# Second pass of a three-pass graph and state-space kernel: two projections as fp16 products, and three pieces of work put at other places

### What does this kernel compute?

```python
x = x + gnn0(layernorm(x), adj)          # degree-normalised (adj + I) @ (x @ W.T + b)
x = x + mamba2(layernorm(x))             # below
x = x + gnn1(layernorm(x), x2, adj)      # adj @ x1 and adj @ x2, three-layer MLPs, merged
x = x + experts(layernorm(x))            # 8 experts, softmax gate

def mamba2(x):
    zxbcdt = x @ W_in                    # 128 -> 256 (z) + 256 + 64 + 64 (xBC) + 4 (dt)
    z, xBC, dt = split(zxbcdt)
    xBC = silu(causal_conv4(xBC))        # 4 taps along time
    xh, B, C = split(xBC)
    dt = softplus(dt + dt_bias)          # A_cum = cumsum(dt * -exp(A_log)) in chunks of 128
    Y = scan(xh, B, C, dt)               # per chunk: scores, states, outputs
    Y = rmsnorm((Y + xh * D) * silu(z)) * norm_w
    return (Y @ W_out) @ W_lin + b_lin
```

### Which lines change?

- `w_in`'s first 512 columns are split once, in the first pass, into fp16 halves `w16` that take the place of the fp32 ones.
- In each block of the second pass, ACT writes a fp16 copy of the turned, normalised `x` (`xt16[:, 0]`), and DVE the remainder (`xt16[:, 1]`), after strips 6 and 7 are split. Two of the three `xBC` projections and the four `z` projections become three fp16 products each; the projection to B and C and the one to dt stay fp32.
- Strips 0 and 1 of the second pass's block 1 are split at the end of block 0 and no longer within `iter1(1)`; in `iter1(1)` one strip and not two is split ahead of the layer norm's last step.
- In `iter1(NB)`, strips 12 and 13 of the third pass move from after the last chunk to the two places between its last products.
- The split of the experts' weights, two DVE instructions over 128 x 2048, moves from before the last block's chunks to the start of the third pass; TensorE waits for it inside the third pass's first block.

```diff
-EARLY = G - 4
+LATE = {12: G, 13: 12, 14: 13}
...
+        w_stage = wide[:, 3]
+        w16 = pc("w_in", 0, 2 * DI).bitcast(F16).rearrange("p (k d) -> p k d", k=2)
...
# TensorE, fill() of iter1
                     elif seam:
-                        for q in range(lo, min(hi, EARLY)):
-                            pe.wait_ge(p1["flo"], q // 2 + 1)
-                            adjacency(2, 0, q, q + 1, feat16, None)
+                        for at in range(lo, hi):
+                            q = LATE.get(at, at)
+                            if q < G - 2:
+                                pe.wait_ge(p1["flo"], q // 2 + 1)
+                                adjacency(2, 0, q, q + 1, feat16, None)
...
-                    for k, bk in ((2, b4), (0, b2), (1, b3)):
-                        mm(bk[:], pc("w_in", DI + k * P, DI + (k + 1) * P), xhat_t[:]).then_inc(p1["proj_ps"], 1)
+                    mm(b4[:], pc("w_in", DI + 2 * P, DI + 3 * P), xhat_t[:]).then_inc(p1["proj_ps"], 1)
+                    wait(pe, p1["xh_lo"], b)
+                    for k, bk in ((0, b2), (1, b3)):
+                        w = slice(DI + k * P, DI + (k + 1) * P)
+                        mm(bk[:], w16[:, 0, w], xt16[:, 0], start=True, stop=False)
+                        mm(bk[:], w16[:, 1, w], xt16[:, 0], start=False, stop=False)
+                        mm(bk[:], w16[:, 0, w], xt16[:, 1], start=False, stop=True).then_inc(p1["proj_ps"], 1)
...
-                        bk = (b6, b7)[c // 2]
-                        ins = mm(bk[:, c % 2 * DI:(c % 2 + 1) * DI], xhat_t[:, c * P:(c + 1) * P], pc("w_in", 0, DI))
+                        zp = (b6, b7)[c // 2][:, c % 2 * DI:(c % 2 + 1) * DI]
+                        t = slice(c * P, (c + 1) * P)
+                        mm(zp, xt16[:, 0, t], w16[:, 0, 0:DI], start=True, stop=False)
+                        mm(zp, xt16[:, 0, t], w16[:, 1, 0:DI], start=False, stop=False)
+                        ins = mm(zp, xt16[:, 1, t], w16[:, 0, 0:DI], start=False, stop=True)
...
+            pe.wait_ge(w_split, 3)
             iter1(1, True, True)
...
-            adjacency(2, 0, EARLY, G - 2, feat16, None)
             pe.wait_ge(p1["flo"], NB + 1)
...
-            pe.wait_ge(experts_loaded, 32)
-            pe.wait_ge(experts_split, 2)
-            pe.wait_ge(parts_set, 6)
...
# TensorE, iter2
                 fill(4)
+                if isinstance(b, int) and b == 1:
+                    pe.wait_ge(experts_loaded, 32)
+                    pe.wait_ge(experts_split, 2)
+                    pe.wait_ge(parts_set, 6)
                 turn2(a)
...
# ScalarE
             make_hi(act, 1, 0, 12, G)
+            make_hi(act, 1, 1, 0, 2)
...
                 if first:
-                    hi(0, AHEAD)
+                    hi(2, 4)
...
                 A(xhat_t[:], tr_ps[:], ACT.Copy).then_inc(p1["xt_sb"], 1)
+                A(xt16[:, 0], tr_ps[:], ACT.Copy).then_inc(p1["xh_hi"], 1)
                 if first:
-                    hi(AHEAD, 8)
+                    hi(4, 8)
...
# VectorE, prepare()
+                V.tensor_copy(w_stage, pc("w_in", 0, 2 * DI)).then_inc(w_split, 1)
+                dve.wait_ge(w_split, 1)
+                V.tensor_copy(w16[:, 0], w_stage).then_inc(w_split, 1)
+                dve.wait_ge(w_split, 2)
+                V.tensor_tensor(w16[:, 1], w_stage, w16[:, 0], ALU.subtract).then_inc(w_split, 1)
...
             V.memset(xbc[:, :, 0:TAPS - 1], 0.0).then_inc(p1["carry"], 1)
+            make_lo(dve, 1, 1, 0, 2)
...
# VectorE, iter1
                 if first:
-                    lo(0, 2)
+                    lo(2, 3)
                 else:
                     lo(AHEAD, 6)
                 norm_apply(n, lambda c: x[:, t0 + c, :], lambda c: xhat[:, c, :])
-                lo(2 if first else 6, 8)
+                lo(3 if first else 6, 8)
+                wait(dve, p1["xt_sb"], b)
+                wait(dve, p1["xh_hi"], b)
+                V.tensor_tensor(xt16[:, 1], xhat_t[:], xt16[:, 0], ALU.subtract).then_inc(p1["xh_lo"], 1)
                 wait(dve, p1["dtraw_ps"], b)
...
-                if isinstance(b, int) and b == NB:
-                    dve.wait_ge(experts_loaded, 32)
-                    V.tensor_copy(experts16[:, :, 0], experts_stage).then_inc(experts_split, 1)
-                    dve.wait_ge(experts_split, 1)
-                    V.tensor_tensor(experts16[:, :, 1], experts_stage, experts16[:, :, 0], ALU.subtract).then_inc(experts_split, 1)
-
...
# VectorE, ahead of the third pass
+            dve.wait_ge(experts_loaded, 32)
+            V.tensor_copy(experts16[:, :, 0], experts_stage).then_inc(experts_split, 1)
+            dve.wait_ge(experts_split, 1)
+            V.tensor_tensor(experts16[:, :, 1], experts_stage, experts16[:, :, 0], ALU.subtract).then_inc(experts_split, 1)
             dve.wait_ge(p1["xdd"], C * NB)
```

More of the change, by code:

```diff
@@ L211, in build @@
         parts_set = sem("parts_set")
+        w_split = sem("w_split")
         x_loaded = sem("x_loaded")
@@ L236, in build @@
                   "end_ps rowT_ps dec dece xT_ps xT rb_ps ee gt_ps m rest mid rows xdt xdd y_ps y0 y y2 ssq rv rms yT_ps yT o_ps "
-                  "x2 x1b st_ps stmul st fhi flo").split()
+                  "x2 x1b st_ps stmul st fhi flo xh_hi xh_lo").split()
         p1 = {n: sem("p1_" + n) for n in names1}
```

### What did one profiled run look like?

The page is one execution under the profiler, slowest core; times in us unless marked ns, Lnnn a source line. Parts: engine busy times, 40 slices in busy tenths (PEclk is TensorE's granted clock), DMA queues, the critical chain, the costliest instruction groups (busy, mean ns, idle before and its releaser), DMA issues.

```text
span 1077.4 us, 19022 instructions
## 1 busy us (share of the span) xinstructions
PE 1011.2 (94%) x5598; PEld 552.7 (51%) x5598; DVE 683.6 (63%) x1598; ACT 556.0 (52%) x853; POOL 255.5 (24%) x363
## 2 busy tenths in 40 slices
PE   3799999999878999999999999989999999999996
PEld 1334444444334656555555656554655556556564
DVE  5768878777445586868687876653544535445366
ACT  4566666666425364636374653422543635436266
POOL 0421222220120524353534434150001010010100
PEclk9989999999989999999999999989999999999999
DMA  9999999999689294959476673808465574655500
GB/s 373 416 417 396 394 398 387 394 392 388 255 333 399 111 335 171 357 173 360 178 299 235 233 291 138 308 24 275 129 237 180 179 254 134 231 185 176 186 1 20
DMA packets 75703, 278.52 MB, mean 259 GB/s; under 512 B 8464, under 2 KB 8464, under 8 KB 75280
## 3 DMA queue, kind: packets, MB, share of 16 engines
q1 hardware_dynamic: 74304, 270.57, 68.1%
q10 hardware_dynamic: 720, 5.38, 1.3%
q0 software_dynamic: 640, 2.10, 0.5%
HBM read 208.80 MB, written 69.21 MB: 258 GB/s over the span
## 4 chain that ended last, share of the span: by engine, by line
PE 51%; ACT 7%; issue 6%; DVE 4%; DMA 1%; POOL 1%; ACTq 0%; DVEq 0%; POOLq 0%; SPq 0%
PE b_ps L389 25%; PE acc_ps L389 22%; DMA ring<-adj_dram 1%; ACT wide L1042 1%; PE tr_ps L389 1%; DVE halves L326 1%; DVE union L1484 1%; PE b_ps L589 1%; ACT L958 1%; ACT L971 1%; ACT wide L968 1%; DVE x L1314 1%; PE b_ps L542 1%; ACT wide L958 1%; DVE stats L1083 1%
## 5 line engine op out<-in xcount | busy, mean ns | idle before, releaser
L326 DVE TENSOR_TENSOR halves<-ring,halves 128x1024 f16<-128x1024 f32 x128 | 151.6, 1218 | 53.3 <-ACT halves L318 52.9
L389 PE MATMUL acc_ps<-ring,feat 128*128 128x512 f16 x768 | 182.3, 381 | 1.4 <-ACT z_t L1012 1.0
L318 ACT ACTIVATE halves<-ring 128x1024 f16<-128x1024 f32 x128 | 130.4, 1049 | 49.0 <-DMA ring<-adj_dram 25.4
L389 PEld LDWEIGHTS acc_ps<-ring,feat 128*128 128x128 f16 x768 | 74.7, 99 | 87.0 <-issue 16.7
L389 PE MATMUL acc_ps<-halves,feat 128*128 128x512 f16 x384 | 92.2, 392 | 24.7 <-DVE halves L326 16.5
L389 PE MATMUL acc_ps<-halves,sup 128*128 128x512 f16 x384 | 95.9, 395 | 11.2 <-DVE halves L326 8.5
L326 DVE TENSOR_TENSOR union<-ring,union 128x1024 f16<-128x1024 f32 x64 | 87.2, 1381 | 27.8 <-ACT union L318 27.7
L389 PE MATMUL acc_ps<-union,feat 128*128 128x512 f16 x384 | 88.4, 379 | 0.8 <-DVE union L326 0.8
L389 PE MATMUL acc_ps<-ring,sup 128*128 128x512 f16 x384 | 89.0, 379 | 0.0
L389 PEld LDWEIGHTS b_ps<-par,wide 128*128 128x128 f32 x640 | 82.5, 191 | 12.4 <-issue 3.3
L1484 DVE TENSOR_TENSOR union<-wide,union 128x512 f16<-128x512 f32 x64 | 44.2, 691 | 68.9 <-ACT wide L1042 68.9
(11 more groups left out here) (210 smaller groups left out, 1645.4 us busy)
## 6 DMA issues: line engine op xcount, KB each, us to landing
ring<-adj_dram SPq DMA_DIRECT2D x192, 512.0 KB, 6.7
ring<-saved_halves SPq DMA_DIRECT2D x192, 512.0 KB, 4.9
saved_halves<-halves SPq DMA_DIRECT2D x96, 512.0 KB, 6.5
saved_halves<-union SPq DMA_DIRECT2D x32, 512.0 KB, 6.6
side<-x_dram SPq DMA_DIRECT2D x4, 512.0 KB, 6.3
out_dram<-x POOLq DMA_DIRECT2D x8, 256.0 KB, 4.1
x<-x_dram ACTq DMA_DIRECT2D x1, 1792.0 KB, 15.4
par<-par_dram ACTq DMA_DIRECT2D x1, 1666.5 KB, 10.2
```

Source lines behind the costliest of these rows:

```text
L318: nc.scalar.activation(buffer(ph, q)[:, 0], ring[:, q % SLOTS], ACT.Copy).then_inc(hi_done, 1)
L326: dve.tensor_tensor(buffer(ph, q)[:, 1], ring[:, q % SLOTS], buffer(ph, q)[:, 0], ALU.subtract).then_inc(lo_done, 1)
L389: return nc.tensor.matmul(o, l, r, start=start, stop=stop, **k)
```

### How fast was the old version?

| | before |
|---|---|
| time, median of 3 runs | 1079.76 us (1078.98 to 1081.38) |
| the profiled execution | 1079.35 us, span 1077.4 us |
| TensorE (PE) busy | 1011.2 us, 94% of the span |
| VectorE (DVE) busy | 683.6 us, 63% |
| ScalarE (ACT) busy | 556.0 us, 52% |
| GpSimd (POOL) busy | 255.5 us, 24% |
| HBM over the span | 258 GB/s |
| mean granted TensorE clock | 0.983 of full |
| DVE subtract to fp16, 128 x 512 | 691 ns |

### What was expected?

It took TensorE as nearly always busy in steady blocks, stopped by ACT's chain to `dece`, and block 1 as bound by transfers. Gains of 2.8, 4.2, about 1.0 and at most 0.2 us sum to 8.2: 1071.5 us, range 1066.5 to 1075.5.

### Did it help?

Run time went down by 0.85%.

| | before | after |
|---|---|---|
| time, median of the runs beside each other | 1079.37 us (4 runs) | 1070.32 us (1068.76 to 1072.0, 4 runs) |
| ratio, 95% interval | 1 | 0.9915, 0.9893 to 0.9938 |
| the profiled execution | 1079.35 us, span 1077.4 us | 1072.0 us, span 1070.2 us |
| TensorE busy | 1011.2 us | 1003.2 us |
| VectorE, ScalarE busy | 683.6, 556.0 us | 693.6, 560.4 us |

The change is faster by 9.05 us of median (by the interval 6.7 to 11.5 us). To see where the time went, five starts in the timeline are enough: the first `z_t` copy of the second pass, the first product with `barred` in block 1 (the first that needs ACT's `dece`), the second `z_t`, the eighth, and the first of the third pass.

What follows compares the result with a forecast made beforehand.

Steps and rivals of the forecast that it cites:

- Block 1 of the second pass: Second pass, block 1: splitting strips 0 and 1 earlier lets the stalled transfer queue run on, gaining 4.2 us.
- Two projections in fp16: Six steady blocks, second pass: two fp16 projections bring ACT's chain forward 0.47 us per block, 2.8 us in all.
- DVE's subtract: Steady blocks: ACT copy and one DVE subtract (0.69 us) make the remainder ready near 437.8, before the fp32 projection ends.
- z in fp16: Steady blocks: products fall from 1.72 to about 1.30 us, but the 0.42 us saved only lengthens the wait for `dece`.
- The split of `w_in`: First pass: its three DVE instructions were counted as costing nothing.
- The seam: Last block: about 1.0 us from moving the experts' weight split and the projection's 0.47; strips 12 and 13, at most 0.2.
- The sum: Whole kernel: all gains together 8.2 us, giving 1071.5 us.

### Why was the prediction right?

The time was forecast at 1071.5 us, 8.2 us below the time before; it came out at 1070.32 us, and 1071.34 us in a second set of runs. The main cause is the early split of two strips, through the transfer queue. The kernel before with that part alone took 1073.05 us against 1079.3 us, ratio 0.9939 (0.9926 to 0.9951), so some 6.6 us of the 8 to 9; with that part alone taken out of the changed kernel, the ratio rose from 0.9915 and 0.9925 to 0.9962, which puts it at 4 to 5 us. That is half of the gain or more.

**Block 1 of the second pass, forecast 4.2 us: right, and the mechanism is shown.** The queue issues in order, and its next entry was a store of strip 0, which DVE had not split. It stood still for 11 us (308.65 to 319.66 us), the transfers ran dry (4 GB/s from 316 to 320 us, 370 after the change), and later strips came late for everything. With the two strips split a block sooner, the store went out at 315.28 us, and the stretch up to the block's chunks fell from 35.91 to 30.98 us. When the strips were kept ready but the queue was held until 320.74 us (it had gone on at 319.66 before), the stretch took 36.24 us again. So it was not TensorE's idle time of 4.26 us in front of the two strips. Nor was it the granted clock of 0.50 behind that idle time: with the early split and all projections in fp32 the clock fell to 0.50 as well, and the stretch took 31.20 us. That transfers bound the rest of the stretch fits the rows, with 416 to 422 GB/s from 332 to 344 us before and 419 to 421 from 328 to 344 after, but no run changed their rate. Of the 4.93 us, 0.23 were lost in the chunks, and the block began 0.52 us later than before, its first copy standing, in this profile, behind ACT's split of those strips: 4.18 us net. That this meets the 4.2 so closely is luck: the late start also contains the cost of the split of `w_in` told below, and over the kernels with the early split and a free queue the stretch took 30.83 to 31.39 us.

**Two projections in fp16, forecast 0.47 us in each of six blocks: right in kind, too large.** A steady block became shorter by 0.38 us (49.45 to 49.07), and the six by 1.92 us together, not 2.8; in a second profile of the same kernel, by 1.29. Two things are missing from the forecast. The first is the size of DVE's subtract, which I priced at 0.69 us. It takes 1.55 us in the steady blocks, because a GpSimd add over tiles of the same size runs at that moment (432.20 to 433.46 us); where that add ran at another time, in blocks 1 and 8, it took 0.68 and 0.69 us. The remainder came just too late, and TensorE began its fp16 products 0.08 us behind the end that a fp32 projection of 0.89 us would have set. The second is a wait that the shorter blocks bring about: ACT's split of a strip ahead of `dece` sometimes stands waiting for its transfer, and TensorE's wait for `dece` grows from 0.42 to as much as 0.85 us. In the first profile one block lost 0.36 us of its 0.38 so; in the second, the six waits together were longer by 1.0 us, which is the whole way from 2.28 (six times 0.38) to 1.29. With fp32 projections the wait was between 0.42 and 0.49 us in all six blocks of three kernels.

**z in fp16, forecast nothing: right; the place was wrong.** I said that the saving of about 0.4 us would lengthen the wait for `dece`. That wait stayed at 0.42 us in the blocks where no strip was late. The saving ended sooner, in front of the product that needs the cumulative sums' copy: 0.25 us of idle time are listed there, and it began 5.75 us after the projections in both kernels. With `z` put back to fp32, the product that waits for `dece` came 24.09 us after the block's start, as with the fp16 one, and the six blocks took 295.95 us against 295.26 and 295.89.

**The split of `w_in`, forecast nothing: wrong.** Its three DVE instructions (0.42, 0.43 and 0.69 us) stand ahead of a copy that TensorE waits for, and TensorE, busy in nearly all of the first pass, waited 1.68 us. The block grew from 32.35 to 33.88 us, and in the second profile, where the granted clock fell to 0.57 behind that wait, to 35.57. Whether it came back by the second pass hung on the clock. At the end of the first pass TensorE waits 2.73 us for ACT in every profile. Before the change the clock fell to 0.73 there (288 to 292 us); in the first profile after it stayed full, the stretch from there to the second pass took 27.83 us and not 28.85, and the second pass began only 0.52 us late, at 314.73 us; in the second it fell to 0.63, and the second pass began 1.74 us late, at 315.95.

**The seam, forecast 1.2 us: 0.89.** The forecast was about 0.5 for the split of the experts' weights, which held up chunk 0, 0.47 for the projection, and at most 0.2 for strips 12 and 13. Without that split TensorE's wait of 0.54 us in chunk 0 is gone, and from the first product with `barred` to the last chunk's last product it takes 24.71 us, where it took 25.47: 0.76 us. The projection brings that first product nearer to the block's start by 0.42 us (23.95 to 23.53). From the last product to the third pass's first copy it takes 7.77 us and not 7.48, so strips 12 and 13 won nothing that shows: the last strip still waits for DVE's last halves. The seam as a whole is too rough a measure for these terms, for the same kernel took 56.01 us in one profile and 56.63 in the other.

**The sum** came nearer than its terms. In the profiled executions 4.93, 1.92 and 0.89 us stand against the forecast 4.2, 2.8 and 1.2, some 1.5 us of cost in the first pass were forecast as nothing, and a clock that happened to stay full at the end of that pass gave about 1 us of it back. That these errors cancel is luck.

What stays open is how much the projections are worth in the whole: the kernel without them had 0.9937 (0.9917 to 0.9958), with them 0.9915 (0.9893 to 0.9938) and 0.9925 (0.9912 to 0.9937), and these intervals overlap.

### What carries over to other kernels?

A queue that is issued in order waits with everything behind an entry that is not ready; look for stretches in which the transfers fall to nothing while engines wait, and find the entry at its head. Here that was worth 4.9 us in its stretch, and they were lost again when the queue was held, although the two strips were ready. Before a product is made cheaper, follow what comes after it to the next copy that another engine makes: 0.4 us in each block were lost one step later. Blocks that become shorter also meet their transfers sooner, and part of the gain can end in front of a late one. Work that is done once still costs its full length if it stands ahead of something that the busiest engine needs.

### What did the runs show of the hardware?

The same DVE subtract over 128 x 512 took 1.55 to 1.63 us in the six steady blocks, where GpSimd adds two tiles at that moment, and 0.68 and 0.69 us in blocks 1 and 8, where it does not:

```profile
329.95 0.68 DVE L1350 TENSOR_TENSOR xt<-xhat_t,xt 128x512 f16<-128x512 f32 x1
```

The Trainium skill, on the page SBUF — State Buffer, section "Who interferes with whom", says that a DVE instruction with two inputs from SBUF contends with a GpSimd instruction that reads SBUF. The trace agrees: the subtract, begun at 432.46 us within the add's 432.20 to 433.46, ended at 434.01, 0.55 us after it.

The granted clock fell to about half in block 1's chunks in some profiles and not in others of the same kernel. The changed kernel had 0.56 in the window from 344 to 348 us, after a wait of 1.93 us and one of 0.95; the second time, with 1.35 and 1.01, it kept the full clock. The chunks took 27.51 and 24.97 us. The first falls towards the lower of the two levels, 1.2 GHz, the second stays at 2.4. In the kernel with the early split alone it fell after waits of 2.06 and 1.02 us. In the four profiles in which it stayed full there, it had fallen to between 0.50 and 0.64 earlier in the same block, and TensorE came to the chunks with less to wait. Idle time alone does not tell it: after the wait of 2.73 us at the end of the first pass, the clock fell in five of the eight profiles and stayed full in three. So a difference of 2.5 us, a third of this change's gain, can come and go between profiles of one kernel, and a stage is better read at a row ahead of such a place than across it.
